# The causal attention's mask products issued directly behind their scores

## What was changed

In the loop over steps, the call of `mask_scores(step)` moves ahead of `scores_t(t)`. The same instructions are issued with the same waits; only TensorE's order differs, and only in steps that have both (steps 13 to 127 of the causal attention). The attention without a mask is not touched.

```diff
--- before.py
+++ after.py
@@ -888,10 +888,10 @@
                         t = step - S_LAG
                         if step < STEPS:
                             scores(step)
+                            if causal:
+                                mask_scores(step)
                         if 0 <= t < STEPS:
                             scores_t(t)
-                        if causal and step < STEPS:
-                            mask_scores(step)
                         if 0 <= t - V_LAG < STEPS:
                             values(t - V_LAG)
                         if step % 8 == 1 and step // 8 - 1 in turn_slot:
```

## The computation

```python
scores = jnp.einsum('bqhd,bkhd->bhqk', q, k) / np.sqrt(hd).astype(np.float32)
causal = jnp.tril(jnp.ones((s, s), bool))
scores = jnp.where(causal, scores, jnp.finfo(scores.dtype).min)
attn = jax.nn.softmax(scores, axis=-1)
o = jnp.einsum('bhqk,bkhd->bqhd', attn, v).reshape(b, s, d)
```

## The kernel as it stood

| what | value |
| --- | --- |
| median of 3 runs (lowest to highest) | 1265.61 us (1259.9 to 1265.61) |
| the profiled execution's own time, and its span | 1263.1 us, 1261.4 us |
| busy over the whole span: PE, DVE, ACT, POOL | 1117.4, 804.6, 741.0, 346.0 us |
| causal stage, 205 to 342 us: PE, DVE, ACT, POOL busy of 137.00 us | 119.88, 107.33, 99.42, 46.54 us |
| granted TensorE clock there | 0.96 |
| DVE reductions waiting for the mask's products, 205 to 345 us | 26.8 us in 43 waits |
| PEld of turned scores (L841) waiting for the maxima's DMA, same stretch | 7.0 us in 14 waits |
| PE values (L860) waiting for the output copy of ScalarE, same stretch | 5.9 us in 14 waits |
| DVE reduction at 255.92 us: idle before it, for the mask | 0.93 us |
| last VectorE split of the maxima at 260.05 us: length | 0.49 us |

### One profiled run, no edit

The page is one execution under the profiler, slowest core; times in us unless marked ns, Lnnn a source line. Parts: engine busy times, 40 slices in busy tenths (PEclk is TensorE's granted clock), DMA queues, the critical chain, the costliest instruction groups (busy, mean ns, idle before and its releaser), DMA issues. The chain is left out here.

```text
span 1261.4 us, 35646 instructions
## 1 busy us (share of the span) xinstructions
PE 1117.4 (89%) x14748; PEld 568.3 (45%) x14748; DVE 804.6 (64%) x1296; ACT 741.0 (59%) x1459; POOL 346.0 (27%) x673
## 2 busy tenths in 40 slices
PE   6997779888889999689999999999978786899996
PEld 2442344333324443256766766766745333222221
DVE  4894246877753333147777776776735555999985
ACT  5312363777744444356676776766745372799994
POOL 0552021333325433134323233332304333100000
PEclk9998676999999999799999999999999996899999
DMA  4000016111014330160021021010010004311100
GB/s 192 1 0 1 0 46 219 41 47 47 16 36 101 72 62 1 53 117 8 8 15 13 8 18 10 8 12 7 8 10 1 1 11 137 127 47 42 41 16 34
DMA packets 134479, 51.61 MB, mean 41 GB/s; under 512 B 103904, under 2 KB 126448, under 8 KB 133680
## 3 DMA queue, kind: packets, MB, share of 16 engines
q1 hardware_dynamic: 134284, 49.32, 16.5%
q10 hardware_dynamic: 36, 0.02, 0.0%
HBM read 33.12 MB, written 15.81 MB: 39 GB/s over the span
## 5 line engine op out<-in xcount | busy, mean ns | idle before, releaser
L2230 DVE TENSOR_REDUCE re_nmax<-ps 128x1 f32<-128x512 f32 x256 | 158.9, 683 | 88.3 <-PE ps L1998 88.3
L2141 ACT ACTIVATE normed<-ps,re_nmax 128x512 f32<-128x512 f32 x256 | 158.8, 688 | 89.6 <-DVE re_nmax L2230 89.6
L2019 PE MATMUL ps<-const,normed 128*128 128x128 f32 x1024 | 145.1, 281 | 7.8 <-ACT normed L2141 5.0
L1049 DVE TENSOR_REDUCE ga_nmax<-ps 128x2 f32<-128x1024 f32 x128 | 147.1, 1216 | 6.8 <-PE ps L805 6.8
L953 ACT ACTIVATE ga_pt<-ps 128x512 f32<-128x512 f32 x256 | 139.2, 598 | 16.3 <-PE ps L841 15.4
L2019 PEld LDWEIGHTS ps<-const,normed 128*128 128x128 f32 x1024 | 108.8, 141 | 36.3 <-ACT normed L2141 24.7
L1049 DVE TENSOR_REDUCE da_nmax<-ps 128x2 f32<-128x256 f32 (+3 forms) x128 | 101.9, 819 | 33.4 <-PE ps L816 32.5
L953 ACT ACTIVATE da_pt<-ps 128x512 f32<-128x512 f32 (+3 forms) x256 | 96.9, 436 | 44.0 <-PE ps L841 41.8
L1479 DVE TENSOR_TENSOR ex_u<-ps,ex_s 128x512 f32<-128x512 f32 x48 | 32.8, 690 | 98.7 <-PE ps L1344 75.8
L2147 ACT ACTIVATE re_pT<-ps 128x512 f32<-128x512 f32 x128 | 76.3, 597 | 28.4 <-PE ps L2019 20.6
L2250 DVE COPY re_pT<-ps 128x512 f32<-128x512 f32 x128 | 82.2, 684 | 10.8 <-PE ps L2019 10.1
(11 more groups left out here) (395 smaller groups left out, 2007.3 us busy)
## 6 DMA issues: line engine op xcount, KB each, us to landing
ex_gates<-gates_scratch SPq DMA_DIRECT2D x4, 2048.0 KB, 14.6
da_qst<-da_stacks SPq DMA_DIRECT2D x32, 96.0 KB, 2.2
da_kst<-da_stacks SPq DMA_DIRECT2D x32, 96.0 KB, 2.3
ga_qst<-ga_stacks SPq DMA_DIRECT2D x32, 96.0 KB
ga_kst<-ga_stacks SPq DMA_DIRECT2D x32, 96.0 KB
da_stacks<-da_qkparts SPq DMA_DIRECT2D x6, 384.0 KB, 3.3
ga_stacks<-ga_qkparts SPq DMA_DIRECT2D x6, 384.0 KB, 2.9
weights<-in_weights SPq DMA_DIRECT2D x1, 2048.0 KB, 7.5
```

Source lines behind the costliest of these rows:

```text
L1049: nc.vector.tensor_reduce(nmax[:, u % 2, :, pr, qt], g.ps[:, 2 * (step % S_GROUPS):2 * (step % S_GROUPS) + 2, 0:keys_of(qt)], AX.X, ALU.ma ...
L2019: last = nc.tensor.transpose(g.ps[:, bank_of("tile", s, idx), bass.ts(kt, 128)], p[:, QUAD_ORDER[idx], bass.ts(kt, 128)], g.c("ident"))
L2141: nc.scalar.activation(p[:, QUAD_ORDER[idx], :], g.ps[:, S_BANK + QUAD_ORDER[idx], :], ACT.Exp, bias=nmax[:, s % 2, idx:idx + 1]).then_inc ...
L2230: nc.vector.tensor_reduce(nmax[:, s % 2, idx:idx + 1], g.ps[:, S_BANK + quad, :], AX.X, ALU.max, negate=True).then_inc(maxed, 1)
```

## Measured

Slower: a run takes 0.57% more time than it did.

| | before | after |
| --- | --- | --- |
| median of 13 runs each | 1265.4 us | 1273.08 us |
| lowest to highest | 1257.21 to 1270.29 us | 1265.88 to 1277.99 us |
| the profiled execution's own time, its span | 1263.1, 1261.4 us | 1276.42, 1274.7 us |
| first split of the maxima, first group to last group | 200.48 to 342.71 us | 200.46 to 352.56 us |
| one group at the full clock | 9.26 us | 9.72 us |

The ratio is 1.0057 (95% interval 1.003 to 1.0084): the change costs some 8 us. The timeline of after, over one group in the middle of the stage; the columns are start, length, engine, line, and idle time before with its releaser.

The account below looks back on a forecast made before the run. The prediction took a loop of latencies through ScalarE, TensorE's turning, a copy and a DMA to bound the causal stage; 0.2 us per group over 14 groups, about 3 us, gave 1268 us, range 1257 to 1277 us.

Parts of the forecast that it names:

- The loop: Causal stage, each group of four heads: repeats every 9.27 us from one landing of the turned maxima to the next.
- VectorE's earlier reduction: Reduction starts earlier, but its split maxima were ready at 260.54, before the turning at 260.79, so its gain falls off the path.
- VectorE's wait behind the landing: VectorE's wait behind the DMA before its reduction, 0.93 us per group, should mostly vanish.
- The cost of a change of shape: TensorE changing from one kind of product to the other: 0.09 us each, two more per step, about 0.2 us.
- I put 0.2 us on each group: Added order on the loop: 0.2 us per group, about 3 us over the 14 groups in which both orders occur.
- two places of the loop: First turned scores after the landing, partly hidden behind running exponentials, and the step ahead of the turning; 0.2 us per group.
- The exponential ahead of the maxima's copy: In the step ahead of the turning, this exponential also starts later; no size of its own was given.
- the outcome given most chance: Whole kernel: time within 0.5% of before, chance 0.57.

## Afterwards

### Why the change made the kernel slower, and where the prediction was off

The main cause: the mask's products have another tile shape than the scores and the turned scores between which they now stand, so TensorE changes shape four times instead of two in each of the six steps of a group (of eight) that have value products. The mask is eight products on 128 rows by 32 columns of TensorE's array; the scores and the turned scores (the same scores with the keys on the partitions) are on 64 rows by 128 columns. Each change costs about 0.1 us at the full clock, and changes that fall between the landing of a group's maxima (their DMA arrives) and the next turning (TensorE transposes the next maxima) lengthen the loop that sets the stage's pace, from 9.26 to 9.72 us for a group of heads. With the mask's products recast to the shape of the scores, in the same new order, a group took 9.26 us and the kernel 0.998 (0.9954 to 1.0006) of the time before.

- **The loop.** The prediction held that a group's time runs from the landing of the maxima through ScalarE's exponentials of the turned scores and its copy of the output to the turning, then through a copy and a DMA to the next landing. The runs bear it out, against 9.26 us in the kernel before and 9.72 us with the new order in every step: the new order only in the five steps from landing to turning gave 9.69 us for a group, only in the other three 9.26 to 9.27 us, as TensorE idles 0.75 us of that stretch in the kernel before.
- **VectorE's earlier reduction is off the path.** The prediction held that the maxima, split by VectorE for the turning, would be ready sooner to no avail. This held: in the kernel after, they are ready 1.27 us ahead of the turning instead of 0.25 us. With the costly shape changes removed the lead was 1.04 us, and the group was still 9.26 us. VectorE's wait behind the landing, which was to mostly vanish, went from 0.93 to 0.29 us, but its waits for the mask from 205 to 345 us rose in all, from 26.8 to 34.1 us.
- **The cost of a change of shape.** The prediction estimated 0.09 us each and two more per step. In the profile after, the mask starts 0.16 us after scores of 128 columns and the turned scores 0.23 us after the mask; with one shape for all three these are 0.07 and 0.11 us. That is 0.09 and 0.12 us more, so the price held; two of a group's eight steps have no added change, which the prediction did not see, but the places on the loop have them. The Trainium skill, "TensorEngine Tiling (Array Packing)", section "Tiling Modes", states that changing the tiling mode, and not just the tile, drains TensorE. The trace agrees that a change costs time, 0.09 to 0.12 us, while products of one shape follow each other without such a gap. That a drain is what takes it is not shown: the mask's first weight load starts together with its first product behind a change (both at 260.44 us) and 0.06 us ahead of it within one shape (263.34 and 263.40 us), so weights loaded late may be part of it.
- **The step that failed: "I put 0.2 us on each group ... about 3 us, to 1268 us."** It measured 0.46 us. The prediction named two places of the loop that feel the two added changes, the turned scores behind the landing and the step ahead of the turning, but took them together for 0.2 us, holding the first as partly hidden behind the running exponentials. It isn't, though it falls one step later than the prediction put it: the second turned scores start 0.21 us later behind the first (1.36 us instead of 1.15 us), ScalarE runs dry for 0.28 us in the middle of the six exponentials, and the value products come 0.21 us later. The second place adds 0.22 us between those value products and the turning, and the stretch from turning to the next turned scores 0.03 us. The exponential ahead of the maxima's copy, whose later start the prediction added to the second place, cost nothing: the copy starts 0.42 us behind the turning before and after. Over 14 groups that is 6.4 us instead of 3.
- **The median.** 1273.08 against 1265.4 us is 7.7 us, with an interval of the ratio that covers about 4 to 11 us; 0.46 us for each of 14 groups lies inside. The stated range of 1257 to 1277 us holds the measured time by its width: the sum forecast about 3 us, and the outcome given most chance, a change within 0.5%, did not come. The profiled execution shows more, 13.3 us of span, in part since the clock stayed at the 1.2 GHz level longer in it (granted 0.50 from 212 to 225 us, 0.86 before): the first four groups lost 4.94 us, some 3 us more than the order alone would give; another 3.4 us lie behind the split of the last group's maxima, and their cause stays open. The clock doesn't make the 0.46 us: they are read between 236 and 340 us, where it was granted in full (1.00) in both profiles. Nor does it look like the cause of the medians' difference: among executions with a mean granted clock of 0.946 to 0.948, four of the kernel after took 1272.11 to 1273.69 us and eight of the kernel before, in the later measurement with a median of 1263.16 us, took 1262.85 to 1266.46 us. Over all executions the median of that clock was 0.947 after (13) and 0.948 before (27).

### What to carry to other kernels

Read a step's products by their shapes (rows by columns) as well as by their dependencies: an order that gathers equal shapes can be worth more than one that feeds a consumer sooner, and a small helper product can often be recast to its neighbours' shape. Before an engine is fed earlier, look whether the end of its work is what the loop waits for; here VectorE gained 1 us of lead in a group and the loop took none of it. And where a chain has two places that feel a delay, check for each how much slack stands there, in the rows, before calling any of it hidden.

### What was not expected of the hardware

Recasting the mask cost TensorE nothing in itself: its four products on 64 rows by 128 columns took 0.11 us until the next product of the same shape started (263.40 to 263.51 us with the mask recast in the new order), its eight on 128 rows by 32 columns 0.12 us until the values started (263.91 to 264.03 us in the kernel with the new order in five of eight steps). What the helper products cost in this chain was set by what stood beside them.
